# A row scatter that takes its indices from the loaded record, with record loads that wait for that scatter

### What is the reference?

```python
logits = jnp.einsum('bsd,de->bse', x, gate_w) + gate_b
scores = jax.nn.softmax(logits, axis=-1)
topk_s, topk_i = jax.lax.top_k(scores, K)          # K = 2 of 8
...
for i in range(n_exp):
    wi = wf[:, i:i + 1]
    h = jax.nn.relu(xf * wi @ w1[i] + b1[i])
    y = h @ w2[i] + b2[i]
    out = jnp.where(wi > 0, y, out)
```

### What does the change do?

Three edits in phase C. The array `c_id` and the copy into it (line 827) are gone. The scatter (833) takes its row numbers directly from the last column of the record in `rc`. Since the record must then stay in its slot until the scatter has read it, SP waits ahead of the record load of item k, beside its other waits, for the landing of the scatter of item k-8.

```diff
--- before.py
+++ after.py
@@ -594,7 +594,6 @@
         c_y = over_x([P, SLOTS_C, D])
-        c_id = over_x([P, SLOTS_C]).bitcast(I32)
         c_ht = over_x([P, 2, H])
@@ -647,6 +646,7 @@
                     wait_items(sp, xb_done, k, SLOTS_C)
+                    stored_before(sp, k % SLOTS_C, k // SLOTS_C)
 
@@ -824,14 +824,13 @@
                     stored_before(pool, q, (k - 1) // SLOTS_C)
                     hold(pool)
-                    pool.tensor_copy(c_id[:, q:q + 1], rc[:, q, D + 1:REC].bitcast(I32))
                     pool.tensor_tensor(xb[:, q, :], rc[:, q, 0:D], eb2[:, bass.ds(e, D)], ALU.add).then_inc(xb_done, 1)
...
                     pool.indirect_dma_start(
-                        out=out, out_offset=bass.IndirectOffsetOnAxis(ap=c_id[:, q:q + 1].bitcast(U32), axis=0),
+                        out=out, out_offset=bass.IndirectOffsetOnAxis(ap=rc[:, q, D + 1:REC].bitcast(U32), axis=0),
                         in_=c_y[:, q, :], in_offset=None, bounds_check=NTOK - 1, oob_is_err=False).then_inc(out_sc[q], 16)
```

### What does the profiler show before the change?

How to read it: one execution, slowest core, us unless ns; L and a number is a source line. 1 busy time by engine, 2 the same in 40 slices (tenths; PEclk the granted TensorE clock), 3 DMA queues, 4 the chain that set the end, 5 groups by cost and what they waited for, 6 DMA issues and landing times.

```text
span 517.9 us, 11000 instructions
## 1 busy us (share of the span) xinstructions
PE 422.0 (81%) x2754; PEld 337.7 (65%) x2754; DVE 375.9 (73%) x1208; ACT 315.9 (61%) x882; POOL 342.7 (66%) x393
## 2 busy tenths in 40 slices
PE   5579999999999869999999845003999999999990
PEld 3246666666666545788687725002999999999990
DVE  4389999999999976756867755700677777777870
ACT  2446666666666654858787856001677777777760
POOL 0145888888888885941455666663477877777772
PEclk9879999999999999999999957555999999999995
DMA  5657655555555442410011111214867777767600
GB/s 149 160 130 186 140 136 128 123 123 122 137 128 123 115 119 51 143 61 1 22 43 37 47 42 48 72 51 125 260 192 194 202 198 197 200 194 195 185 33 6
DMA packets 44669, 62.42 MB, mean 121 GB/s; under 512 B 6703, under 2 KB 30130, under 8 KB 42561
## 3 DMA queue, kind: packets, MB, share of 16 engines
q1 hardware_dynamic: 40000, 52.92, 40.1%
q0 software_dynamic: 4320, 8.47, 4.7%
q10 hardware_dynamic: 288, 0.34, 0.2%
HBM read 48.45 MB, written 13.71 MB: 120 GB/s over the span
## 4 chain that ended last, share of the span: by engine, by line
PE 39%; POOL 24%; issue 20%; DMA 13%; ACT 1%; POOLq 1%; DVE 0%; SPq 0%; ACTq 0%; DVEq 0%
PE bank L687 13%; PE bank L703 13%; DMA expert_regions<-row_buffers,row_i 12%; POOL states L1640 12%; POOL row_buffers L1625 3%; POOL x_sb L1653 3%; POOL xn L1631 3%; POOL expert_regions L566 2%; PE bank L349 2%; PE bank L968 2%; PE bank L373 2%; PE bank L993 2%; PE bank L694 2%; POOL o_scale L1647 1%; PE bank L386 1%
## 5 line engine op out<-in xcount | busy, mean ns | idle before, releaser
L833 POOL DMA_INDIRECT out_rows<-x_sb x71 | 71.0, 999 | 34.5 <-issue 27.1
L566 POOL DMA_INDIRECT expert_regions<-row_buffers,row_i x64 | 62.8, 981 | 39.1 <-DMA expert_regions<-row_buffers,row_i 27.6
L1640 POOL TENSOR_TENSOR states<-states,queries 128x1024 f32<-128x1024 f32 x32 | 75.4, 2361 | 10.3 <-DVE states L1470 10.3
L703 PE MATMUL bank<-ew,x_sb 128*128 x568 | 79.3, 283 | 0.1
L687 PE MATMUL bank<-x_sb,slab 128*128 128x128 f32 x568 | 78.3, 282 | 0.9 <-DMA slab<-in_slabs 0.5
L1470 DVE TENSOR_TENSOR_SCAN states<-bank,kv 128x512 f32<-128x512 f32 x64 | 72.8, 1200 | 0.4 <-issue 0.2
L687 PEld LDWEIGHTS bank<-x_sb,slab 128*128 128x128 f32 x568 | 70.6, 196 | 2.5 <-issue 1.1
L703 PEld LDWEIGHTS bank<-ew,x_sb 128*128 128x128 f32 x568 | 69.3, 192 | 2.3 <-issue 0.3
L968 PE MATMUL bank<-states,con 128*128 128x256 f32 x256 | 61.9, 386 | 9.7 <-POOL states L1640 8.6
L787 DVE TENSOR_SCALAR x_sb<-bank,slab 128x128 f32<-128x128 f32 x142 | 42.9, 344 | 28.3 <-PE bank L687 28.3
L968 PEld LDWEIGHTS bank<-states,con 128*128 128x128 f32 x256 | 47.7, 191 | 21.2 <-POOL states L1640 12.5
(11 more groups left out here) (187 smaller groups left out, 874.0 us busy)
## 6 DMA issues: line engine op xcount, KB each, us to landing
slab<-in_slabs SPq DMA_DIRECT2D x71, 258.0 KB, 3.0
kv<-values_by_head SPq DMA_DIRECT2D x32, 512.0 KB, 5.7
x_sb<-expert_regions SPq DMA_DIRECT2D x71, 65.0 KB
x_sb<-in_x SPq DMA_DIRECT2D x32, 128.0 KB, 6.1
values_by_head<-row_buffers SPq DMA_DIRECT2D x16, 256.0 KB, 2.1
out_rows<-x_sb POOLq DMA_INDIRECT x71, 3.6
expert_regions<-row_buffers,row_i POOLq DMA_INDIRECT x64, 2.3
expert_regions<-pad_record SPq DMA_DIRECT2D x9, 65.0 KB, 2.4
```

Of the source, the lines that this page charges most:

```text
L566: pool.indirect_dma_start(out=regions, out_offset=bass.IndirectOffsetOnAxis(ap=row_i[:, q, g:g + 1].bitcast(U32), axis=0), in_=rec[:, ring ...
L703: ins = pe.matmul(bank[6 + s][:, 0:D], c_ht[:, s, c * P:(c + 1) * P], ew2[:, bass.ds(e * HC + c * D, D)], start=(c == 0), stop=(c == HC - 1))
L833: pool.indirect_dma_start(out=out, out_offset=bass.IndirectOffsetOnAxis(ap=c_id[:, q:q + 1].bitcast(U32), axis=0), in_=c_y[:, q, :], in_of ...
L1640: pool.tensor_tensor(half, half, queries[:, s, :].unsqueeze(1).to_broadcast([P, VL, T]), ALU.mult).then_inc(q_applied, 1)
```

### How fast was the old version?

| | us |
|---|---|
| median of three runs | 519.15 |
| lowest, highest | 518.60, 520.02 |
| the profiled execution | 520.02 |
| its span in the trace | 517.9 |
| first record load of phase C | 355.17 |
| first and last scatter to the output issued | 368.63, 508.10 |

### Did it help?

Change in run time: +1.6%.

The changed kernel took 527.14 us (median of six runs, 525.23 to 532.07), 1.0157 of the kernel before, 95% interval 1.0121 to 1.0193. Its profiled execution took 527.13 us with a span of 525.0 us, 7.1 us over the one of before (520.02, span 517.9). 525.4 was predicted, in 519.3 to 531.3.

The account below looks back on a forecast made before the run. The prediction took TensorE to bound phase C. Copy 0, index column 0 and wait +5.4 us, added to the profiled execution's 520.02 us, gave 525.4 us, in a range of 519.3 to 531.3.

Parts of the forecast that it names:

- What bounds the kernel: Phase C: runs at TensorE's pace, busy 120.00 of 120 us, so lost time cannot be won back.
- The copy, 0 us: GpSimd in phase C: removing 71 copies of about 0.20 us only adds idle time ahead of the scatter; 0 us.
- the indices from the record, 0 us: GpSimd's scatter: reading its 128 indices from a strided column costs between 0 and the copy's 0.2 us; taken as 0.
- The added wait ends last, and closes a loop of eight: SP's record load: waits longest for the scatter's landing; even loop 16.61 us, odd 16.24, against a round of 16.08.
- Item 8's records 0.6 us late: Start of the loop in phase C: load moves to 372.88, records arrive at 375.33, after line 739's start at 374.73.
- The sum, 5.4 us: Phase C: copy 0, index column 0, wait +5.4 us, the middle of 4.2 and 6.6.
- the 1.2 us for the spread of the landings: Phase C loop: allowance for late landings not given back by early ones, raising 4.2 us to 5.4.
- upper term for a landing, 3.9 us: Scatter's landing: 3.9 us for the median 3.6 makes the even loop 16.91 us and the loss 6.6 us.
- the prediction's own rule: Phase C: the latest loop sets all, so an even item's 0.53 us per round over 7.9 rounds costs 4.2 us.
- The slab, 0 us: Slab load behind the waiting record load: needed only at line 687, late only with the slowest landings; nothing added.
- The rival of short landings: Scatters meet quieter queues, land in 2.3 us, even loop 15.31 us: 520; chance 0.17 together with the wait doing nothing.
- the likeliest case: Phase C: the loop is too long for the round; 521 to 531.3 us, most likely 525.4, chance 0.80.

Follow-up runs that it names:

- 9 slots: Changed kernel with nine slots for the records, the record load of item k waiting for the scatter of item k-9: 0.9972 of the kernel before, again 1.0007.
- 16: Changed kernel with 16 slots for the records, the record load of item k waiting for the scatter of item k-16: 0.9973 of the kernel before.
- wait alone: Kernel before with only SP's added wait, the copy into c_id kept: 1.0257 of the kernel before, again 1.0213.
- the first trace: Changed kernel's profiled execution from its first set of runs: ratio 1.0157, scaling line 151.0 us from first to last start.
- the second trace: Changed kernel unaltered, run and traced again in a second set: 1.0202 of the kernel before, scaling line 152.7 us from first to last start.
- half the slab: Changed kernel where items 8 to 70 load only the first half of their slab's columns, 129 KB for 258 KB: 1.0041 of the kernel before.
- one waiting item in eight: Changed kernel with 16 record slots, only every eighth item waiting for the scatter eight before, others for 16 before: 1.0018 of the kernel before.

### Why was the prediction right or wrong?

**What bounds the kernel.** Right. TensorE was at 120.00 of 120 us in the kernel before, with 9 slots, with 16 and with the doubled copy; what it lost with the wait was never regained.

**The copy, 0 us; the indices from the record, 0 us.** Right. A second copy gives 0.9999, wait alone and changed kernel are the same (1.0213, 1.0202), and both versions with more slots stand at the time of before. GpSimd's idle time took up the copies: with 16 slots it is 8.0 us longer over 60 items, 0.13 us each and not the 0.2 us expected.

**The added wait ends last, and closes a loop of eight.** Right, and the strongest reading: SP waits 40 times for a landing, and one more slot removes the loss entirely while SP waits nearly as much.

**Item 8's records 0.6 us late.** Wrong. Item 8's scaling came 17.6 us behind item 0's, 355.59 to 373.23, as before (357.07 to 374.73). I had taken the steady landing of 3.6 us for the first scatter. But SP had stopped issuing loads, and item 8's load started at 369.78, 2.88 us behind the scatter's start at 366.90 and not 4.25. The DMA engines' share from 365 to 380 us was 0.44 where it had been 0.83: the wait quiets the queues that the landing depends on.

**The sum, 5.4 us.** The mechanism was right and its size too small: 8.7 us in the first trace, 10.4 in the second. The term that was too small is the 1.2 us for the spread of the landings. Its upper term for a landing, 3.9 us, was read from a row that covers few scatters: the profile gives a time to landing only where it has all completions of a slot, here for seven of the 60. Each scatter adds 16 to its slot's semaphore, one at a time, and counted by those steps 34 of the 60 can be read: 3.44 us on the mean, seven of them over 3.9 us, the longest 5.00. The long landings were there before the change. In the changed kernel the releases of a load (landing and SP's reaction, counted from starts) ran from 2.54 to 5.44 us, and in the second trace a single record load stands with 4.54 us and a landing with 5.26 us in the chain, where my upper terms were 3.05 us for the load and 3.9 us for the landing:

```profile
408.57 4.54 DMA x_sb<-expert_regions
...
471.17 5.26 DMA out_rows<-x_sb
```

The middle of the loop came out near the forecast. In the second trace, where most completions are recorded, a release took 4.06 us on the mean for even and 3.76 us for odd items (3.99 and 3.65 in the first; I had 4.25 and 3.88), and a record load 2.51 and 2.60 us. With 9.92 us from the scaling to the scatter, as before, this makes 16.49 and 16.28 us for my 16.61 and 16.24, against a round of 16.08. By the prediction's own rule, 7.9 rounds of the even loop's excess, that is 3.2 us of the 10.4. That rule is not confirmed: in the changed kernel the late steps fall on odd items as often as on even ones, and the kernel with half the slab lost 2.8 us with a mean loop of 15.34. How much of the loss is the mean's and how much the spread's was not separated by a run.

Each late item costs TensorE its lateness once, 0.3 to 1.3 us, and the slots' loops carry it on to all later items. The ten of the first trace add up to 7.8 of its 8.7 us, the 15 of the second to 9.7 of 10.4. That is more than the one late item per round that the prediction counted. The timeline gives a reason, which no run tests: a late item also holds up the scatters of the three items ahead of it (line 739 to the scatter took 11.1 to 11.4 us for items 47 to 49, ahead of the late item 50, and 9.9 us where nothing is late). So it makes room only for the few items just behind it, and the next ones are as tight as before: in the first trace 26, 33 and 39 were late, and then 50, 57, 63 and 69.

SP's strict order (an early landing behind a late one has to wait) adds little: in the second trace 46 of the 63 releases can be split, a load started 0.59 us (even) or 0.26 us (odd, both medians) behind its own scatter's landing, and only in six of the 46 more than 0.3 us later than that. The spread is that of the landings themselves.

**The slab, 0 us.** Slightly wrong in the first trace, where TensorE's weight loads waited 1.8 us for it in two places between 365 and 500 us; the second trace has no such wait. That a late slab costs time is not shown beyond that.

**The rival of short landings.** It was the right counter-argument with too weak a cause. Landings do get short when the queues are quiet, as with half the slab or with one waiting item in eight. But the changed kernel moves as many bytes per item as before, and the DMA share only falls from 0.72 to 0.68 (380 to 480 us), so they stay slow on the mean: 3.42 us in its second trace for 3.44 before. The 0.68 that the prediction took for the steady part was already diluted by the last 12 us of its window, in which no record load is issued any more. The rule of the Trainium skill that I weighed ("DMA: Bandwidth & Descriptors", "Anatomy of one DMA — SWDGE (gpsimd) path", 2.0 us plus the bytes over 436 GB/s, by which I estimated some 2.15 us for a scatter of 64 KB) agrees with this case where the queues are quiet: the last scatters of the kernel before took 2.1 us, and the first of the changed kernel 2.88 us with SP's reaction of some 0.65 us in it. Where the DMA engines are at 0.68 to 0.72 the traces differ from it, 3.4 us on the mean, and the measurement decides.

**The direction and the chances.** Slower by 1.6%, as the likeliest case had it. Of the signs named ahead, SP's wait, the clock of 1.00 and line 739's waits of once or twice a round (5.0 us in the first trace, 7.8 in the second) came as said; "even items above all" did not. That 525.4 lies within 2 us of 527.14 is in part luck: the rise was added to the slowest of three executions, 0.9 us over their median, and the rise itself was 1.2% against 1.6% and, in the second set, 2.0%.

### What carries over to other kernels?

When a buffer's release moves from its last reader to a DMA's landing, count the loop it closes: load, work, landing, reaction, against slots times the step of the engine that sets the pace. Do not compare medians with that; the pace-setting engine keeps every late arrival and gets nothing for the early ones, so a loop near the round's length loses (here some 9 to 10 us over 63 items), and one whose mean fits can still lose (here 2.8 us with half the slab), while one slot more (here a 520-byte column per partition) costs nothing and removes it all. And an instruction saved on an engine that idles ahead of its next wait is worth nothing, so nothing may be paid for it.

### What did the runs show that I had not expected?

- The same scatter of 64 KB releases its successor in 2.5 to 5.6 us within one stage. Halving the load traffic beside it (DMA share 0.68 to 0.48) took 0.56 us off the mean, 3.82 to 3.26 us.
- A wait in an issuing queue seems to shorten what it waits for, since nothing else is issued meanwhile: 2.84 to 2.92 us from scatter to load in six of eight cases with a single waiting item, 3.82 us on the mean with all of them waiting.
- 46 us of waiting in SP's queue cost nothing with nine slots and about 9 us with eight. The total of a queue's waits says nothing of their price; how far the loads run ahead does.
- The profile's time to landing covered seven of 60 scatters in the kernel before, and its maximum of 3.9 us missed seven longer ones, up to 5.00 us. An upper term read from such a row needs the count behind it.
